# Selective scan of a four-direction block: from channels on partitions to positions on partitions

## The diff under test

The scan is laid out anew. Positions stand on the partitions, 127 to a chunk (19 chunks in each direction, the last one padded), the 192 channels of one image and the 16 states on the free axis; one step is one direction, one chunk and one image, so there are 152 steps, in 28 blocks of two or three chunks. In a step TensorE makes `A*cum` for all states by products with a diagonal matrix that is loaded from memory, ScalarE reads them from PSUM once as `exp` and once as `sigmoid`, VectorE multiplies gate, `b` and `dt*x` in one instruction for each state, TensorE makes the running sum over positions as a product with a triangle of ones (two states in one product), and VectorE multiplies that sum by `c` and `phi` in one instruction for each state. Row 127 of the state tile holds the sum that is carried to the next chunk and enters the product as one more row. GpSimd folds the 16 states into one row of `y`, TensorE turns it back to channels, and VectorE adds it to the output. The softplus and the running sum of `dt` are done for a block of up to 381 positions at a time, and `1e12` is multiplied into `dt*x`. For the two transposed directions GpSimd permutes the input once, and it goes through HBM. The diff, cut to its core:

```diff
+CH = 127
+NCH = -(-L // CH)
+BLOCKS = (3, 3, 3, 3, 3, 2, 2)
+BW = CH * max(BLOCKS)
+DG = 32
+SCALE = 1e12
 def scan(nc, d, s):
-    units = [(k, c, t) for k in range(K) for c in range(NCHUNK) for t in range(TILES)]
+    pairs = [(n, n + 1) for m in (0, 2, 4, 6) for n in (m, m + N // 2)]
+    NP = len(pairs)
...
+            own = range(starts[j], starts[j] + BLOCKS[j])
+            for c in (own[::-1] if k % 2 else own):
+                steps += [(k, c, b, len(blocks) - 1) for b in range(B)]
+    slots = range(-7, Q + 2)
+    order = lambda T: (("exp", T + 1), ("gate", T + 2)) if T % 2 == 0 else (("gate", T + 2), ("exp", T + 1))
...
         @block.tensor
+            def free_banks():
+                nonlocal fills
+                if fills >= 2:
+                    pe.wait_ge(taken, fills - 1)
+                fills += 1
+                return 2 * ((fills - 1) % 2)
+            def decay_sums(q, j):
...
+                at, off = free_banks(), offset(q)
                 for i in range(2):
+                    t, m, r = (b, 0, 2 * DG * j + DG * i) if j < 2 else (2, 1, HALF * b + DG * i)
+                    mm = nc.tensor.matmul(ps_s[0:CH, at + i, :], cum[r:r + DG, n % 2, t, off:off + CH],
+                                          s.adiag[r:r + DG, k % 2, m, :], start=True, stop=True)
+                mm.then_inc(filled, 1)
...
+            def running_sum(q, p):
+                k, c, b, _ = steps[q]
+                g, rows = NP * q + p, CH if first_in_chain(q) else 128
+                pe.wait_ge(r_done, g + 1)
+                if g >= 2:
+                    pe.wait_ge(h_done, g - 1)
+                n0 = pairs[p][0]
+                nc.tensor.matmul(ps_sum[:, g % 2, 0:2 * E], s.tri[0:rows, k % 2, :],
+                                 hr[0:rows, b, n0:n0 + 2, :].rearrange("p n e -> p (n e)"),
+                                 start=True, stop=True).then_inc(summed, 1)
...
+            for T in slots:
+                if valid(T - 2):
+                    turn_back(T - 2)
+                for p in range(NP):
+                    if valid(T):
+                        running_sum(T, p)
+                    if p < 6 and valid(order(T)[p // 3][1]):
+                        decay_sums(order(T)[p // 3][1], p % 3)
+                    if p == 2 and T + 6 in first_of:
+                        steps_of(first_of[T + 6], (0, 1))
+                        steps_of(first_of[T + 6], (2,))
+                    if p == 3 and valid(T + 2):
+                        turn(T + 2)
+                if T + 7 in first_of:
+                    step_rows(first_of[T + 7])
         @block.scalar
+            def decay_of(q, j):
+                if j == 0 and q >= 2:
+                    act.wait_ge(h_done, NP * (q - 1))
+                at = next_banks()
+                nc.scalar.activation(
+                    phi[0:CH, q % 2, :, 64 * j:64 * (j + 1)].rearrange("p n (g e) -> p g n e", e=DG),
+                    ps_s[0:CH, at:at + 2, :].rearrange("p g (n e) -> p g n e", e=DG), ACT.Exp,
+                    scale=-1.0).then_inc(taken, 1)
+            def gate_of(q, j):
+                if j == 0 and q >= 2:
+                    act.wait_ge(r_done, NP * (q - 1))
...
+                    wgt[0:CH, q % 2, :, 64 * j:64 * (j + 1)].rearrange("p n (g e) -> p g n e", e=DG),
+                    ps_s[0:CH, at:at + 2, :].rearrange("p g (n e) -> p g n e", e=DG), ACT.Sigmoid,
+                    bias=s.eps[0:CH, 1:2]).then_inc(taken, 1)
...
         @block.gpsimd
+            def fold(q, half):
+                n0 = N // 4 * half
+                a, b = (hr[0:CH, steps[q][2], m:m + N // 4, :] for m in (n0, n0 + N // 2))
+                pool.wait_ge(h_done, NP * q + NP // 2 * (half + 1))
...
+                p_.tensor_tensor(quarter[0:CH, half], a, b, ALU.add).then_inc(folded, 1)
+            def rest_of(q):
+                x, y = quarter[0:CH, 0], quarter[0:CH, 1]
+                pool.wait_ge(folded, 2 * (q + 1))
+                link(pool, pool_step, p_.tensor_tensor(x, x, y, ALU.add))
+                link(pool, pool_step, p_.tensor_tensor(x[:, 0:2], x[:, 0:2], x[:, 2:4], ALU.add))
...
+                p_.tensor_tensor(ysl[0:CH, q % 3, :], x[:, 0], x[:, 1], ALU.add).then_inc(y_row, 1)
...
         @block.vector
+            def prepare(n):
...
+                    prep.inc(v_.tensor_tensor_scan(out, a, a, before, ALU.add, ALU.max))
...
+                prep.inc(v_.scalar_tensor_tensor(dtx[:, n % 2, :, 0:w], dt[:, :, 0:w], SCALE, positions(n),
+                                                 ALU.mult, ALU.mult))
...
+            def inputs(q, p):
+                b = steps[q][2]
+                if p == 0:
+                    dve.wait_ge(taken, done["gate", q])
+                    dve.wait_ge(bc_copied, q + 1)
+                if q >= 2 and p % (NP // 2) == 0:
+                    dve.wait_ge(folded, 2 * (q - 2) + 1 + p // (NP // 2))
+                for n in pairs[p]:
+                    ins = v_.scalar_tensor_tensor(hr[0:CH, b, n, :], wgt[0:CH, q % 2, n, :], bcs[0:CH, q % 4, n:n + 1],
+                                                  ps_m[0:CH, q % 2, 0:E], ALU.mult, ALU.mult)
+                ins.then_inc(r_done, 1)
+            def states(q, p):
+                b, g = steps[q][2], NP * q + p
+                if p == 0:
+                    dve.wait_ge(taken, done["exp", q])
+                dve.wait_ge(summed, g + 1)
+                for i, n in enumerate(pairs[p]):
+                    ins = v_.scalar_tensor_tensor(hr[:, b, n, :], ps_sum[:, g % 2, i * E:(i + 1) * E],
+                                                  bcs[:, q % 4, N + n:N + n + 1], phi[:, q % 2, n, :],
+                                                  ALU.mult, ALU.mult)
+                ins.then_inc(h_done, 1)
...
+            for T in slots:
+                for p in range(NP):
+                    if valid(T + 1):
+                        inputs(T + 1, p)
+                    if valid(T):
+                        states(T, p)
+                    if p == 2 and valid(T - 2):
+                        add_y(T - 2)
+                if valid(T + 2):
+                    copy_bc(T + 2)
+                if T + 3 in first_of:
+                    prepare(first_of[T + 3])
+            dve.wait_ge(y_added, Q)
+            for t in range(TILES):
+                v_.tensor_tensor(rows(s.ysum[:, t, :]), rows(s.ysum[:, t, :]),
+                                 s.xi[:, t, 0:L].rearrange("p (w h) -> p h w", h=H), ALU.add).then_inc(y_added, 1)
```

More of the change, by code:

```diff
@@ L275, in scan @@
 def scan(nc, d, s):
-    units = [(k, c, t) for k in range(K) for c in range(NCHUNK) for t in range(TILES)]
-    U, G4 = len(units), N // GRP
+    pairs = [(n, n + 1) for m in (0, 2, 4, 6) for n in (m, m + N // 2)]
+    NP = len(pairs)
+    blocks, steps = [], []
+    for k in range(K):
+        starts = [sum(BLOCKS[:j]) for j in range(len(BLOCKS))]
+        for j in (range(len(BLOCKS))[::-1] if k % 2 else range(len(BLOCKS))):
+            blocks.append((k, starts[j], BLOCKS[j], len(steps)))
+            own = range(starts[j], starts[j] + BLOCKS[j])
+            for c in (own[::-1] if k % 2 else own):
+                steps += [(k, c, b, len(blocks) - 1) for b in range(B)]
+    Q, NB = len(steps), len(blocks)
+    slots = range(-7, Q + 2)
+    valid = lambda q: 0 <= q < Q
+    first_of = {blk[3]: n for n, blk in enumerate(blocks)}
+    last_step = lambda n: blocks[n + 1][3] - 1 if n + 1 < NB else Q - 1
+    first_in_chain = lambda q: q < B or steps[q - B][0] != steps[q][0]
+    offset = lambda q: CH * (steps[q][1] - blocks[steps[q][3]][1])
+    order = lambda T: (("exp", T + 1), ("gate", T + 2)) if T % 2 == 0 else (("gate", T + 2), ("exp", T + 1))
+    done, n = {}, 0
+    for T in slots:
+        for i, (what, q) in enumerate(order(T)):
+            if valid(q):
+                n += TILES
+                done[what, q] = n
+            if i == 0 and T + 6 in first_of:
+                n += 2
+        if T + 7 in first_of:
+            n += 1
     with ExitStack() as ctx:
@@ L339, in scan @@
[L339 to L352, removed]
+        low = s.low[:, :, :].rearrange("p b l -> p (b l)")[:, 0:4 * TILES * BW].rearrange(
+            "p (a t n) -> p a t n", a=4, t=TILES)
@@ new lines, in scan @@
+        rows_set, pool_step, dt_ready, folded, y_row = (
+            sem("n_rows_set"), Count(sem("n_pool_step")), sem("n_dt_ready"), sem("n_folded"), sem("n_y_row"))
+        permuted, staged = sem("n_permuted"), sem("n_staged")
+        prep, prepared, bc_copied, r_done, h_done, y_added = (
+            Count(sem("n_prep")), sem("n_prepared"), sem("n_bc_copied"), sem("n_r_done"), sem("n_h_done"),
+            sem("n_y_added"))
+        adiag_in = [sem("n_adiag_in0"), sem("n_adiag_in1")]
+        x_in = [sem(f"n_x_in{i}") for i in range(3)]
@@ L354, in _, with positions, y_part @@
+        block = ctx.enter_context(nc.Block())
+        def positions(n):
+            k, c0, size, _ = blocks[n]
+            if k < 2:
```

(194 more changed lines are left out.)

432 lines of the change are left out of this document (83 added, 349 removed).

## What the kernel has to compute

```python
xs = jnp.stack([xf, xf[..., ::-1], xt, xt[..., ::-1]], axis=1)
dbc = jnp.einsum('bkcl,krc->bkrl', xs, x_proj_w)
dlt, b, c = (dbc[:, :, :R], dbc[:, :, R:R + N], dbc[:, :, R + N:])
dlt = jnp.einsum('bkrl,kdr->bkdl', dlt, dt_proj_w) + dt_proj_b[None, :, :, None]
dlt = jax.nn.softplus(dlt)
dA = dlt[..., None] * A_log[None, :, :, None, :]
phi = jnp.exp(-jnp.cumsum(dA, axis=3))
dbx = dlt[..., None] * jnp.swapaxes(b, 2, 3)[:, :, None] * xs[..., None]
h = phi * jnp.cumsum(dbx / (phi + 1e-12), axis=3)
y = jnp.einsum('bkdln,bknl->bkdl', h, c) + Ds[None, :, :, None]
```

## Where the time went without the edit

| | |
|---|---|
| time, median of 3 runs | 3259.14 us (3253.87 to 3268.63) |
| the profiled execution: time, span | 3250.5 us, 3248.5 us |
| busy: DVE | 2706.9 us, 83% |
| busy: PE | 2236.9 us, 69% |
| busy: POOL | 1958.4 us, 60% |
| busy: ACT | 1886.0 us, 58% |
| granted TensorE clock, mean | 0.882 |

### Profiler output for the unedited kernel

One profiled execution on the slowest core, in us unless ns is written; L12 is line 12 of the kernel. 1 busy time (PEld: TensorE's weight loads), 2 busy tenths in 40 slices (PEclk: granted clock), 3 DMA queues, 4 the chain that ended last, 5 costly groups with the idle time before them and its releaser, 6 DMA issues. The chain is left out here.

```text
span 3248.5 us, 26416 instructions
## 1 busy us (share of the span) xinstructions
PE 2236.9 (69%) x7538; PEld 1148.5 (35%) x7538; DVE 2706.9 (83%) x2653; ACT 1886.0 (58%) x2077; POOL 1958.4 (60%) x1018
## 2 busy tenths in 40 slices
PE   6566666666666667666676766767666678568996
PEld 3222332333323223222232322323222244248992
DVE  6589999999998998988989899898899957954336
ACT  2656666666665666765656666666576535342336
POOL 0777777777777677866677677776777626500001
PEclk9789888889888898888888888898899898789997
DMA  1000000000000000000000000000000010010210
GB/s 47 2 0 0 0 0 0 0 0 0 0 1 0 0 0 1 0 1 0 0 0 0 0 1 0 0 0 0 0 1 0 0 41 22 0 29 1 61 35 26
DMA packets 6397, 22.26 MB, mean 7 GB/s; under 512 B 1949, under 2 KB 3149, under 8 KB 5482
## 3 DMA queue, kind: packets, MB, share of 16 engines
q1 hardware_dynamic: 5906, 19.32, 2.3%
q0 software_dynamic: 208, 1.41, 0.1%
q10 hardware_dynamic: 168, 0.16, 0.0%
HBM read 19.12 MB, written 1.77 MB: 6 GB/s over the span
## 5 line engine op out<-in xcount | busy, mean ns | idle before, releaser
L560 POOL TENSOR_TENSOR n_inp<-n_inp,n_dtx 128x768 f32<-128x768 f32 x576 | 1191.0, 2090 | 514.5 <-ACT n_inp L498 511.6
L385 PE MATMUL n_ps_y<-s_low,s_ident 128*128 128x384 f32 x2304 | 980.8, 554 | 0.8 <-DVE s_low L674 0.8
L498 ACT ACTIVATE n_inp<-n_cum,s_eps,s_neg_a 128x768 f32<-128x768 f32 x576 | 545.2, 1017 | 193.7 <-DVE s_low L663 179.8
L379 PE MATMUL n_ps_b<-n_split,s_sel 96*128 96x512 bf16 x864 | 247.0, 372 | 494.4 <-DVE s_low L663 476.7
L385 PEld LDWEIGHTS n_ps_y<-s_low,s_ident 128*128 128x128 f32 x2304 | 485.6, 217 | 242.0 <-issue 86.0
L674 DVE TENSOR_TENSOR s_low<-s_low,n_ps_c 128x768 f32<-128x768 f32 x576 | 549.0, 953 | 25.5 <-DVE s_low L663 0.7
L379 PE MATMUL n_ps_c<-n_split,s_sel 96*128 96x384 bf16 x1152 | 321.6, 365 | 353.3 <-DVE s_low L674 348.2
L663 DVE TENSOR_TENSOR_SCAN s_low<-n_decay,n_h_last,n_ps_b 128x768 f32<-128x768 f32 x288 | 522.2, 1813 | 37.7 <-DVE n_ps_b L646 30.5
L646 DVE TENSOR_TENSOR n_ps_b<-n_inp,n_ps_b 128x768 f32<-128x768 f32 x432 | 413.1, 956 | 132.3 <-PE n_ps_b L379 116.9
L493 ACT ACTIVATE n_decay<-n_dt,s_neg_a 128x768 f32<-128x768 f32 x576 | 492.0, 925 | 31.6 <-DVE s_low L663 26.2
L507 ACT ACTIVATE s_low<-n_ps_x 128x768 f32<-128x768 f32 x144 | 116.6, 809 | 437.6 <-PE n_ps_x L379 437.1
(11 more groups left out here) (206 smaller groups left out, 2985.7 us busy)
## 6 DMA issues: line engine op xcount, KB each, us to landing
s_tw<-in_tw SPq DMA_DIRECT2D x8, 648.0 KB, 4.7
p_ti<-in_ti SPq DMA_DIRECT2D x8, 432.0 KB, 3.7
f_x<-in_x SPq DMA_DIRECT2D x2, 864.0 KB, 9.0
g_x<-in_x SPq DMA_DIRECT2D x2, 864.0 KB, 9.3
c_x<-in_x SPq DMA_DIRECT2D x2, 864.0 KB, 8.1
s_xp<-in_xp POOLq DMA_DIRECT2D x1, 1296.0 KB, 13.2
out<-s_x SPq DMA_DIRECT2D x1, 864.0 KB, 4.6
s_c<-in_c SPq DMA_DIRECT2D x1, 576.0 KB, 9.2
```

The source lines that it names most:

```text
L379: mm = nc.tensor.matmul(out, s.sel[:, bass.ds(n, 1), lo:lo + EM].rearrange("p a c -> p (a c)"), split[:, par, ty, a:b], start=True, stop=True)
L385: mm = nc.tensor.matmul(ps_y[:, i, 0:PIECE], s.ident[:, :], hc[:, hc_slot, i * PIECE:(i + 1) * PIECE], start=start, stop=stop)
L498: nc.scalar.activation(inp[:, slot(u, 0, n), :], cum[:, u % 2, :], ACT.Sigmoid, scale=s.neg_a[:, ecol(t), k * N + n:k * N + n + 1], bias=s ...
L560: p_.tensor_tensor(x, x, dtx[:, u % 2, :], ALU.mult).then_inc(qdx_ready, 1)
```

## Timing with the edit

Change in run time: +17.7%.

The change made the kernel slower: 3839.6 us (3807.0 to 3860.9) against 3258.0, a ratio of 1.177 with a 95% interval of 1.168 to 1.186. The forecast was 2900 us. The scan, from its first products to its last, takes 3060 us in the profiled execution (3807.0 us), where it took 2512; the rest of the program is nearly as long as before (745 us against 737).

A forecast was written before the change was run, and what follows sets the result against it. VectorE was taken to bound the scan at 13.9 us per step: 152 x 13.9 = 2110, plus 50 fill and 15 last add, against about 2530; 355 us less, about 2900 us, range 2660 to 3200.

The forecast's parts named there:

- TensorE's price, about 9 us per step: Scan, TensorE: twelve products of 512 columns and eight of 384, with the turns, about 9 us per step, fitting under VectorE.
- the 13.9 forecast for VectorE: Scan, VectorE per step: 10.6 us short instructions, about 2.1 copy, adds and preparation, about 1.2 waits; 13.9 us.
- The sum: Whole kernel: 152 x 13.9 = 2110 us, plus 50 pipeline fill and 15 last transposed add, for the scan; about 2900 in all.
- the forecast gain: Whole kernel: 355 us less, from about 2530 with the scan's start; chance of faster 0.86.
- VectorE's instructions of 192 elements: Scan, VectorE: 32 short instructions per step, about 0.42 us each, 0.33 with 0.08 overlapping; 10.6 us per step.
- The folds on GpSimd: Scan, GpSimd: folds at 2.09 us for 768, with its softplus share about 10 us per step, under VectorE.
- the activations on ScalarE: Scan, ScalarE: six of 1024 elements at 1.02 us for 768; with table load and softplus share about 10.5 us per step.
- 1.2 had been allowed for all waits: Scan, VectorE: waits of about 1.2 us per step, including steps where a block's softplus lets ScalarE or GpSimd pass VectorE.
- The way in which it was said to turn out slower: Scan: no overlap of short PSUM-source instructions (0.42 us each), every pair waiting; 17 us per step, about 3390 us; slower 0.11.

## Afterwards

### Why the prediction was wrong

**The main cause.** After the change TensorE sets the pace, and it was forecast to fit under VectorE. With the operands of the products for `A*cum` read as bf16 and nothing else changed, the kernel took 3156.8 us instead of 3839.6: the f32 price of these 1824 products, together with the clock at which they are paid, is worth 683 us, more than the whole slowdown of 582.

**The step that failed: TensorE's price, about 9 us per step, from a row in which a 384-column product started every 0.32 us.** Twelve products of 512 columns and eight of 384 were priced by it, and the row was read as one product of the program for each record. A product of f32 operands is two records: the depthwise convolution in the front part writes 6 x 9 = 54 products and its 384-column group in the profile counts 108 (the row behind the 0.32 us, a later convolution, counts 108 too), and the identity product, written 1152 times, stood there 2304 times. So the price was 0.65 us, and the counts beside the rows would have shown it. At the full clock the step needs 15 to 16 us of TensorE, above the 13.9 forecast for VectorE. The Trainium skill, page "FP8 and Floating Point Precision", section "TensorE Precision Notes", says that true FP32 takes four passes through the array; the runs agree, with a ratio of 3.8: two 512-column products over 128 rows took 1.71 us in f32 and 0.45 in bf16.

Without overlap the step would have needed 18 us, but the two 32-row products of a pair run side by side in part: their four instructions took 1.06 us, and 1.71 over all 128 rows. Next to 32-row products a running sum took 0.84 us instead of 0.65, so that a change between 32-row and 128-row products costs about 0.2 us. The pair's 1.06 is as much above half of 1.71 (0.85); that this is the same cost is an estimate, as it takes the overlap to be complete. The Trainium skill, page "TensorEngine Tiling (Array Packing)", section "Key Properties", states both, independent tiles and a drain at a change of mode, and the trace agrees with 1.06 us against 1.71 and 0.84 against 0.65.

**What the sum left out: the clock.** The sum took TensorE at its full clock throughout. In the scan the mean granted clock was 0.84 of full, that is 2.4 GHz for two thirds of the time and 1.2 GHz for about 980 us. A round of one running sum and one pair of the other products took 1.90 us at the one and 3.58 at the other, so that work would have taken 980 x 1.90 / 3.58 = 520 us at full: the clock cost about 460. That is an estimate, and so is what it leaves: about 2600 us of scan at the full clock against 2512 before. By this estimate TensorE's price alone would have eaten all of the forecast gain; the clock makes the loss large.

**Why the clock stays low.** Idle time doesn't account for it. In the kernel after, VectorE's preparation of a block leaves TensorE without work for 5 us, and the clock is at half for some 21 us from there on; but it fell about 1553 us too, where TensorE was idle only 0.31 of 5 us. With the preparation spread over the step TensorE's idle time in the scan was halved (237 us to 126, in shorter stretches), and the clock was lower, 0.77 instead of 0.83, and the kernel took 3928 us. How long it stays at half goes with what TensorE runs. With the 32-row products spread over 128 rows, a quarter more time in each round, TensorE idled about as long as before (229 us), the clock still fell behind idle stretches but came back within 10 us, its mean rose from 0.83 to 0.97, and the kernel took 3919 us. With the running sums, the products over 128 rows, shortened to bf16, it fell to 0.53 and the kernel took 4019, although TensorE had less to do. The Trainium skill, page "TensorE: Matmul & The Clock Gate", Part 1, says that the gate follows how busy TensorE has recently been; here it stayed at half through stretches in which the records have TensorE busy almost without a break (20.2 of 21 us). No run tells whether it is the few rows, the running side by side or the changes between 32 and 128 rows that keep the clock low: the spread over 128 rows takes away all three.

**What was right.** VectorE's instructions of 192 elements were forecast at 0.42 us, 0.33 from one to the next; they took 0.41, and two 0.74 from the first's start to the second's end. The folds on GpSimd (1.8 us for 768) and the activations on ScalarE (1.02 and 1.11 us for 1024) were no dearer than forecast. When TensorE was relieved and kept its clock (bf16 products over 128 rows, clock 0.92), the scan went at 14.8 us per step, against the 13.9 forecast, and the kernel took 3026 us, within the forecast's range of 2660 to 3200. What is above 13.9 is mostly waiting: VectorE waited 315 us for running sums in that kernel, 2.1 us per step, where 1.2 had been allowed for all waits. That run adds up four groups of channels in its decays and rounds them: it shows the pace of the other engines, not a kernel to use.

**The way in which it was said to turn out slower**, VectorE's short instructions not overlapping and every pair waiting for the round trip, wasn't what happened. VectorE did wait 1042 us for running sums, but with the other products on TensorE shortened, and the banks and the round trip as they were, that wait fell to 441 us.

| the kernel after, with | us | clock, 200 to 2300 us | us per step |
|---|---|---|---|
| nothing else | 3839.6 | 0.83 | 19.8 |
| products for `A*cum` in bf16 | 3156.8 | 0.83 | 15.6 |
| running sums in bf16 | 4018.7 | 0.53 | 21.2 |
| both in bf16 | 3081.1 | 0.53 | 15.1 |
| VectorE's preparation spread | 3928.1 | 0.77 | 20.7 |
| products for `A*cum` over 128 rows | 3919.0 | 0.97 | 20.5 |
| the same in bf16 | 3026.0 | 0.92 | 14.8 |

The last column is the time from the first running sum to the last, divided by 152.

### What to carry to other kernels

Before a price is taken from a row, set its count beside the count in the program: where the trace has two instructions for one f32 product, each record is half of the price. When work moves to an engine that had idle time, add up its whole new step at that engine's real price and clock first; a recurrence turned into f32 products moved the bound to TensorE, although the short instructions that it gave VectorE cost what was forecast. And on TensorE a cut in work isn't always a cut in time: look at the granted clock of the stretch before and after.

### What the runs showed of the hardware

The mean clock of a busy TensorE went down when its 128-row products became shorter, from 0.83 to 0.53 with the running sums in bf16; it went up to 0.97 when the other products went over four times the rows. An idle stretch of 4.4 to 5.5 us was followed by half the clock in both the kernel after and the one with all products over 128 rows; in the stretch shown of the first it lasted over 21 us, in the second never 10.

VectorE's scan over 381 positions, all operands in SBUF, took 1993 ns on the mean in the kernel after, where GpSimd folds at the same time, and 1002 ns in the kernel with the preparation spread, where no scan met an instruction of GpSimd. The 1993 is a mean of two kinds: the scans that lay wholly within GpSimd's instructions took 2.49 us, the others about 1.00. GpSimd slows as well. The end of a block in the kernel after, GpSimd's timeline while VectorE is in its scans and the product:

```profile
1498.19 2.33 POOL L550 TENSOR_TENSOR n_quarter<-n_quarter 127x768 f32<-127x768 f32 x1
1500.60 1.51 POOL L551 TENSOR_TENSOR n_quarter<-n_quarter 127x384 f32<-127x384 f32 x1
1502.19 1.57 POOL L554 TENSOR_TENSOR n_ysl<-n_quarter 127x192 f32<-127x192 f32 x1
```

Elsewhere in the same kernel the second and third of these took 1.00 and 0.59 us. The short products of VectorE, with one source in PSUM, took 0.41 us on the mean in every kernel, whether GpSimd was at work beside them or not. The Trainium skill, page "SBUF — State Buffer", section "Who interferes with whom", says that VectorE with two SBUF inputs and GpSimd contend for a shared pair of ports, and that with one SBUF input, outside VectorE's two-port modes, they don't; the trace agrees with both, 2.49 us against 1.00 for the scans and 0.41 either way for the short products.
